# Attention plus mixture-of-experts layer on 8 cores: expert weights spread ahead of the last weighted values, the second gate's exponential as a power on GpSimd, and the second chunk weighted two experts at a time

## The edit

1. Chunk 0: the first two weight products are issued before the last weighted values. The weight products use four banks in turn in place of two, and `down` for tiles 0 to 3 and the gate and up product of tile 7 stand ahead of the last `project_out`; that of tile 8 stands behind it. VectorE weights tiles 1 to 4 in a row.
2. Gate: the top two are taken from the logits instead of from the scores. `max` replaces the separate maximum, the two largest logits are exponentiated beside the sixteen (18 columns for each of two token tiles, 36 elements a partition), and only these two are divided by the sum. For chunk 1 the exponential is `e ** lg` on GpSimd, and ScalarE's two table loads around its own exponential go away. Chunk 0 keeps ScalarE's exponential.
3. Chunk 1: the weights of two tiles are spread into one PSUM bank of 512 columns, and one VectorE instruction weights both tiles. The third pair and the fourth wait for the weighting two pairs before.
4. The final normalisation of the first two token tiles moves from VectorE to GpSimd.

```diff
--- before.py
+++ after.py
@@ -107,13 +107,14 @@
 FFN = [(c, k) for c in range(NCH) for k in range(NT)]
 ROUTED = NT - 1
 UNROUTED = 6
-WEIGHT_RING = 2
+BANK_READ = [0, 0, 0, 0, 1, 3, 4, 5]
+PAIRS = ROUTED // 2
 FFN_RING = 3
 LATE_RING = FFN_RING + 1
 FFN_TURNS = [TURNS, TURNS + 2, TURNS + 3]
 GATED_AT = {TURNS + 3: [0, 1]}
 SILUS_AT = {TURNS + 2: [0, 1], TURNS + 3: [2, 3]}
-LATE_GATES = [range(0, 5), range(5, 7), range(7, 8), range(8, 10), (), ()]
+LATE_GATES = [range(0, 5), range(5, 7), range(7, 9), (), (), ()]
 
 
 def at_least(engine, semaphore, value):
@@ -189,14 +190,14 @@
         rstd = sb("rstd", [P, 2, NPAIR, 1])
         epst = sb("epst", [P, TT, 1])
         mhalf = sb("mhalf", [P, TT, 1])
-        logit = sb("logit", [P, TT, NE])
-        nmax = sb("nmax", [P, TT, 1])
-        lg = sb("lg", [P, TT, NE])
-        ex = sb("ex", [P, TT, NE])
+        euler = sb("euler", [P, TT, NE + 2])
+        ranked = sb("ranked", [P, TT, NE + 8])
+        logit, top = ranked[:, :, 0:NE], ranked[:, :, NE:NE + 8]
+        lg = sb("lg", [P, TT, NE + 2])
+        ex = sb("ex", [P, TT, NE + 2])
         esum = sb("esum", [P, TT, 1])
         einv = sb("einv", [P, TT, 1])
-        sc = sb("sc", [P, TT, NE])
-        top = sb("top", [P, TT, 8])
+        share = sb("share", [P, TT, 2])
         topi = sb("topi", [P, TT, 8], U32)
         topf = sb("topf", [P, TT, 8])
         iota = sb("iota", [P, TT, 2, NE])
@@ -243,6 +244,7 @@
             sem("pre_done"), sem("stats_done"), sem("var_done"), sem("veps_done"), sem("rstd_done"), sem("x1_done"))
         res_done, stats2_done, var2_done, veps2_done, rstd2_done, ob_done = (
             sem("res_done"), sem("stats2_done"), sem("var2_done"), sem("veps2_done"), sem("rstd2_done"), sem("ob_done"))
+        ob_early = sem("ob_early")
         stored = sem("stored")
 
         gate_steps, lg_done, ex_done, cc_hi, cc_done = (
@@ -276,9 +278,15 @@
             bank = banks[k % LATE_RING if c > 0 else (k - EARLY) % FFN_RING]
             return bank[:, 0:CHUNK], bank[:, CHUNK:2 * CHUNK]
 
-        def weight_bank(c, k):
-
-            return [ps_z[:, 0:CHUNK], [ps_s[:, 1, BANK:BANK + CHUNK], ps_m[:, 0:CHUNK]][c]][k % WEIGHT_RING]
+        def weight_bank(k):
+
+            left, right = ps_s[:, 0, BANK:BANK + CHUNK], ps_s[:, 1, BANK:BANK + CHUNK]
+            low, first = ps_z[:, 0:CHUNK], ps_m[:, 0:CHUNK]
+            return [right, first, left, low, right, left, low, right][k - 1]
+
+        def pair_bank(p):
+
+            return [ps_m, ps_z][p % 2][:, :]
 
         def down_bank(t):
             return ps_t[:, t, 0:E]
@@ -340,7 +348,7 @@
                         swap_heads(n + 2, 0)
                         swap_heads(n + 2, 1)
                 for t in range(NPAIR):
-                    sp.wait_ge(ob_done, t + 1)
+                    sp.wait_ge(*((ob_early, t + 1) if t < TT else (ob_done, t - TT + 1)))
                     sp.dma_start(out[t * P:(t + 1) * P, :], ob[:, t, :]).then_inc(stored, 16)
                 sp.wait_ge(stored, NPAIR * 16)
 
@@ -382,6 +390,7 @@
                     masked_after(mask2, DH).then_inc(consts, 1)
                     nc.gpsimd.memset(epst[:, :, :], EPS)
                     nc.gpsimd.memset(mhalf[:, :, :], -0.5)
+                    nc.gpsimd.memset(euler[:, :, :], float(np.e))
                     nc.gpsimd.memset(sel[:, :, :].bitcast(F32), 0.0)
                     nc.gpsimd.memset(cT[:, :, :].bitcast(F32), 0.0)
                     nc.gpsimd.iota(iota[:, :, :, :], pattern=[[0, 2 * TT], [1, NE]], base=0, channel_multiplier=0,
@@ -463,8 +472,14 @@
                         if WGU_STEPS[k] == g:
                             split_expert_weights(k)
                 deviation(0, NPAIR - 1, NPAIR, var_done, NPAIR, veps_done, rstd_done)
+                pool.wait_ge(lg_done, 2)
+                nc.gpsimd.tensor_tensor(ex[:, :, :], euler[:, :, :], lg[:, :, :], ALU.pow).then_inc(ex_done, 1)
                 for t in range(NPAIR):
                     deviation(1, t, t + 1, var2_done, t + 1, veps2_done, rstd2_done)
+                    if t < TT:
+                        at_least_apart(pool, rstd2_done, t + 1, passed_pool)
+                        nc.gpsimd.tensor_scalar(ob[:, t, :], res[:, t, :], mv[:, 1, t, 0:1], rstd[:, 1, t, 0:1],
+                                                ALU.subtract, ALU.mult).then_inc(ob_early, 1)
 
             @block.tensor
             def _(pe):
@@ -679,16 +694,29 @@
                         pe.wait_ge(su_done, q + 1 - LATE_RING)
                     gate_and_up(c, k, ffn_banks(q)).then_inc(gu_done, 1)
 
-                def expert_weights(c, k):
+                def expert_weights(k):
 
                     if k == 1:
-                        pe.wait_ge(m_freed, M_OF["wT", c] + 1)
+                        pe.wait_ge(m_freed, M_OF["wT", 0] + 1)
                         pe.wait_ge(sel_steps, 2)
-                    if c == 0 and k == 2:
+                    elif k == 3:
+                        pe.wait_ge(su_done, 7)
+                    elif k == 4:
                         pe.wait_ge(z_done, GROUPS)
-                    at_least(pe, hid_done, c * ROUTED + max(k - WEIGHT_RING, 0))
-                    nc.tensor.matmul(weight_bank(c, k), sel[:, HIDDEN[k], :], cT[:, c, :], start=True,
+                    else:
+                        at_least(pe, hid_done, BANK_READ[k - 1])
+                    nc.tensor.matmul(weight_bank(k), sel[:, HIDDEN[k], :], cT[:, 0, :], start=True,
                                      stop=True).then_inc(b_done, 1)
+
+                def weights_of_two(p):
+
+                    if p == 1:
+                        pe.wait_ge(m_freed, M_OF["wT", 1] + 1)
+                    pe.wait_ge(hid_done, ROUTED + max(p - 2, 0))
+                    for i in range(2):
+                        last = nc.tensor.matmul(pair_bank(p)[:, i * CHUNK:(i + 1) * CHUNK],
+                                                sel[:, HIDDEN[2 * p - 1 + i], :], cT[:, 1, :], start=True, stop=True)
+                    last.then_inc(b_done, 1)
 
                 def down(c, k, tiles=range(TT)):
                     if k == 0:
@@ -702,7 +730,7 @@
 
                             pe.wait_ge(res_done, TT)
                     else:
-                        pe.wait_ge(hid_done, c * ROUTED + k)
+                        pe.wait_ge(hid_done, k if c == 0 else ROUTED + (k + 1) // 2)
                     for t in tiles:
                         last = nc.tensor.matmul(down_bank(t), hid[c][:, HIDDEN[k], t * P:(t + 1) * P],
                                                 wd[:, HIDDEN[k], :], start=k == 0, stop=k == NT - 1)
@@ -726,22 +754,26 @@
                         scores(turn)
                     if turn in FFN_TURNS:
                         gate_up(EARLY + FFN_TURNS.index(turn))
+                expert_weights(1)
+                expert_weights(2)
                 for part in range(V_PARTS[-1]):
                     weighted_values(GROUPS - 1, part)
 
-                for k in range(EARLY + len(FFN_TURNS), NT):
-                    gate_up(k)
-                    expert_weights(0, k - NT + 3)
-                for k in range(2):
-                    down(0, k)
-                    expert_weights(0, k + 3)
+                down(0, 0)
+                expert_weights(3)
+                expert_weights(4)
+                down(0, 1)
+                down(0, 2)
+                gate_up(7)
+                down(0, 3)
+                expert_weights(5)
                 shared(("out", NPAIR - 1))
-                for k in range(2, NT - 2):
-                    if k < ROUTED - 2:
-                        expert_weights(0, k + 3)
+                gate_up(8)
+                for k in range(4, 7):
+                    expert_weights(k + 2)
                     down(0, k)
                 shared(("xT", NPAIR - 1))
-                for k in range(NT - 2, NT):
+                for k in range(7, NT):
                     down(0, k)
                 shared(("logits", 1))
 
@@ -749,16 +781,14 @@
                     gate_up(NT + k)
                 shared(("wT", 1))
                 gate_up(NT + UNROUTED)
-                for k in range(1, 3):
-                    expert_weights(1, k)
-                for k in range(UNROUTED + 1, NT):
-                    gate_up(NT + k)
-                for k in range(3, 5):
-                    expert_weights(1, k)
-                for k in range(5):
-                    down(1, k)
-                    if k + 5 < NT:
-                        expert_weights(1, k + 5)
+                for p in range(1, 3):
+                    weights_of_two(p)
+                    gate_up(NT + UNROUTED + p)
+                down(1, 0)
+                for p in range(1, 3):
+                    weights_of_two(p + 2)
+                    down(1, 2 * p - 1)
+                    down(1, 2 * p)
 
                 for t in range(TT):
                     for k in range(ROUTED - 3, NT):
@@ -889,17 +919,15 @@
                         silu(q)
```

(117 more changed lines are left out.)

## The computation

```python
x = L0_attn_x                                   # (4, 1024, 128) f32
x = _layernorm(x + attn(x, Wq, bq, Wk, bk, Wv, bv, proj), axis=-1)   # 16 heads of 64, causal
x = _layernorm(x + ffn(x, ...), axis=-1)

# ffn, per token, E = 16 experts of width I = 64, TOP_K = 2, plus a shared expert of width 128
logits = einsum('th,eh->te', x, gate_w)
scores = softmax(logits, axis=-1)
topk_w, topk_idx = top_k(scores, 2)
combine = zeros((T, E)).at[arange(T)[:, None], topk_idx].add(topk_w)
act = silu(einsum('th,ehi->tei', x, w_gate)) * einsum('th,ehi->tei', x, w_up)
routed = einsum('tei,eih,te->th', act, w_down, combine)
shared = (silu(x @ ws_gate) * (x @ ws_up)) @ ws_down
return routed + shared
```

## Baseline

| | |
|---|---|
| median of 3 runs | 181.95 us (180.9 to 182.97) |
| profiled execution, its own time | 181.71 us |
| its span (slowest core; all 178.0 to 180.1) | 180.1 us |
| PE busy | 162.0 us, 90% |
| DVE busy | 121.2 us, 67% |
| ACT busy | 104.6 us, 58% |
| POOL busy | 82.6 us, 46% |
| share of PE in the chain that ended last | 76% |

### Its profile

The page is one execution under the profiler, slowest core; times in us unless marked ns, Lnnn a source line. Parts: engine busy times, 40 slices in busy tenths (PEclk is TensorE's granted clock), DMA queues, the critical chain, the costliest instruction groups (busy, mean ns, idle before and its releaser), DMA issues.

```text
span 180.1 us, 5382 instructions; the slowest of 8 cores (178.0 to 180.1 us)
## 1 busy us (share of the span) xinstructions
PE 162.0 (90%) x1668; PEld 118.9 (66%) x1668; DVE 121.2 (67%) x316; ACT 104.6 (58%) x250; POOL 82.6 (46%) x126
## 2 busy tenths in 40 slices
PE   5679998999999899999989999999999996898790
PEld 2346576667567766765776666678677785797690
DVE  1488978886747688574778858576884615448853
ACT  3543488785758478665846866585698805026200
POOL 7499334443725345422443578979677000100303
PEclk9999999999999999999999999999999998799998
DMA  5849983203608000370720018040000004000000
GB/s 106 232 95 233 275 303 85 71 0 78 159 13 206 21 4 0 63 177 0 172 69 0 4 36 197 5 118 5 0 4 0 4 14 102 2 0 4 18 15 29
DMA packets 15323, 13.13 MB, mean 73 GB/s; under 512 B 9280, under 2 KB 11200, under 8 KB 15296
## 3 DMA queue, kind: packets, MB, share of 16 engines
q1 hardware_dynamic: 13952, 12.27, 27.4%
q10 hardware_dynamic: 1344, 0.53, 1.1%
HBM read 4.14 MB, written 0.26 MB: 24 GB/s over the span
## 4 chain that ended last, share of the span: by engine, by line
PE 76%; issue 6%; DVE 5%; ACT 4%; DMA 3%; POOL 2%; ACTq 1%; SPq 1%; POOLq 0%; DVEq 0%
PE ps_z L606 20%; PE ps_t L586 12%; PE ps_s L554 10%; PE ps_m L474 9%; PE ps_s L532 6%; PE ps_m L618 5%; PE ps_s L474 4%; PE ps_t L707 3%; DMA raw<-w_v 3%; ACT probs L806 2%; PE ps_s L517 2%; PE ps_z L474 1%; DVE negmax L932 1%; DVE qk L916 1%; POOL split L393 1%
## 5 line engine op out<-in xcount | busy, mean ns | idle before, releaser
L354 POOL TENSOR_SCALAR probs<-probs,rinv 128x128 f32<-128x128 f32 (+7 forms) x64 | 47.6, 747 | 53.4 <-DVE rinv L938 53.4
L932 DVE TENSOR_REDUCE negmax<-ps_s 128x1 f32<-128x128 f32 (+7 forms) x64 | 48.2, 753 | 13.0 <-PE ps_s L517 12.8
L806 ACT ACTIVATE probs<-ps_s,negmax 128x128 f32<-128x128 f32 (+7 forms) x64 | 47.7, 745 | 6.0 <-DVE negmax L932 5.1
L606 PE MATMUL ps_z<-pt,v 128*64 128x256 f32 (+1 forms) x320 | 38.4, 368 | 0.5 <-DVE pt L783 0.4
L781 ACT COPY pt<-ps_t 128x384 f32<-128x384 f32 (+5 forms) x48 | 23.0, 479 | 24.7 <-PE ps_t L586 24.5
L783 DVE COPY pt<-ps_t 128x384 f32<-128x384 f32 (+5 forms) x48 | 26.5, 553 | 13.9 <-PE ps_t L586 13.9
L586 PEld LDWEIGHTS ps_t<-ident,probs 64*128 64x128 f32 x576 | 23.6, 139 | 9.4 <-issue 8.1
L586 PE MATMUL ps_t<-ident,probs 64*128 64x64 f32 x576 | 28.9, 229 | 0.1
L554 PE MATMUL ps_s<-kq 64*128 64x320 f32 (+3 forms) x96 | 26.0, 376 | 1.9 <-ACT probs L806 1.8
L606 PEld LDWEIGHTS ps_z<-pt,v 128*64 128x64 f32 x320 | 20.9, 136 | 10.1 <-issue 1.8
L554 PE MATMUL ps_s<-qk 64*128 64x320 f32 (+3 forms) x96 | 26.2, 379 | 0.4 <-ACT probs L806 0.2
(11 more groups left out here) (133 smaller groups left out, 209.3 us busy)
## 6 DMA issues: line engine op xcount, KB each, us to landing
kq<-qk SPq DMA_DIRECT2D x8, 512.0 KB, 6.2
kq<-qk SPq DMA_DIRECT2D x8, 256.0 KB, 3.6
raw<-w_gate_up SPq DMA_DIRECT2D x2, 512.0 KB, 7.3
zs<-zt SPq DMA_DIRECT2D x8, 128.0 KB, 2.4
zs<-pt SPq DMA_DIRECT2D x6, 128.0 KB, 2.4
pw<-proj SPq DMA_DIRECT2D x1, 512.0 KB, 7.7
wd<-w_down SPq DMA_DIRECT2D x1, 512.0 KB, 6.3
raw<-w_qk SPq DMA_DIRECT2D x1, 384.0 KB, 6.6
```

Of the source, the lines that this page charges most:

```text
L354: nc.gpsimd.tensor_scalar(row, row, rinv[:, h, g % RING:g % RING + 1], SCALE, ALU.mult, ALU.mult).then_inc(probs_done, 1)
L606: last = nc.tensor.matmul(ps_z[h * DH:(h + 1) * DH, i0 * P:2 * P], v[:, kt, cols], pt[:, h, gm % 2, kt, i0:2, :].rearrange("p i q -> p (i ...
L806: nc.scalar.activation(probs[:, h, g % RING, 0:w], score_tile(g, h), ACT.Exp, bias=negmax[:, h, g % RING:g % RING + 1], accum_out=rowsum[: ...
L932: nc.vector.tensor_reduce(negmax[:, h, g % RING:g % RING + 1], score_tile(g, h), AX.X, ALU.max, negate=True).then_inc(max_done, 1)
```

## Forecast, written ahead of the run

The prediction took one chain through TensorE to bound the last 40 us. It summed 1.0 us to the logits, 0.5 us at the gate and 1.6 us in the last stretch: 181.95 - 3.1 = 178.8 us, range 177.0 to 181.8.

## Timing with the edit

The kernel now needs 1.3% more time.

The changed kernel took 184.69 us (median of 4 runs, 184.29 to 184.99) against 182.46 us before (4 runs), a ratio of 1.013 with a 95% interval of 1.0079 to 1.018: slower by over a per cent, where 178.8 us, 3.1 us faster, had been forecast. The profiled execution took 184.88 us; its cores span 181.8 to 183.3 us, those before 178.0 to 180.1.

What follows compares the result with a forecast made beforehand.

Steps and rivals of the forecast that it cites:

- The size of the power: Chunk 1's gate: the GpSimd power takes about 2 us for 36 elements; TensorE's 0.78 us wait shrinks, winning 0.5 us.
- What hides it: Chunk 1's gate: index search, cast and hits on VectorE hide the power of about 2 us for the most part.
- The other side: Chunk 1's gate: power over 6 us holds TensorE's ring about 4 us more; about 184 us, chance 0.13.
- The projection 0.4 us sooner: Projection of z: more down products fit into the wait for z's transfers, so it begins about 0.4 us sooner.
- Less work ahead of the row transpose: Between projection and logits: less TensorE work stands ahead of the row transpose, whose input was ready; another 0.6 us won.
- Pairs and the closed-up last stretch, 1.6 us: Last stretch: four wide weightings and two norms fewer on VectorE let TensorE run nearly closed up; 1.6 us won.
- The tail behind the last product: Behind TensorE's last products: this stretch stays unchanged.

## Review

### Why the prediction was wrong

The change was forecast to win 3.1 us and lost 2.2 us. The main cause of the loss is the exponential of chunk 1's gate as a power on GpSimd: it takes 6.14 us for 36 elements a partition, where ScalarE takes 0.23 us for the same ones. With it put back on ScalarE and all else changed, the kernel took 178.98 us against 181.77 us before (ratio 0.9805); with this power (over 32 elements, 5.44 us) as the only change to the kernel before, 187.97 us against 181.87 us (ratio 1.0366). The gate is the step that turns the logits into the weights of the experts; chunk 1 is the second half of the core's rows.

1. **The size of the power: wrong, and the step that failed.** The prediction took 0.56 us for one element, put about 2 us for 36 and counted a gain of 0.5 us for that stage. One row gives one number for two unknowns, a fixed part and a part per element, and the prediction in effect called the row mostly fixed. Measured were 0.56 us for 1 element, 1.02 for 4, 5.44 for 32 and 6.14 for 36: about 0.4 us fixed and 0.16 us per element. The range from "all fixed" (0.56 us) to "all per element" (20 us) should have been the starting point, with the spread of the forecast made from it.

2. **What hides it: overstated.** The prediction said that VectorE's gate work which needs no exponential (the index search, the cast and the hits) would cover it for the most part. This work ends 1.0 us after the power begins, so that is all the cover there is. With the power over 4 elements alone (1.02 us, the exponentials of the sum left out) VectorE just had no wait. The full power left it waiting 5.22 us, and TensorE 5.45 us in place of 0.78 us. By that, even the 2 us of the forecast would have held VectorE for about 1 us, an estimate (2 less 1.0 us).

3. **The other side: right in mechanism, incomplete in price.** The prediction named this very case as its strongest rival, a power of over 6 us for which TensorE, with its ring of PSUM banks full, waits about 4 us more, at about 184 us, and gave slower by over 1% a chance of 0.13. The wait came, at 4.7 us more than before. What the price left out is the granted clock: after a wait of 5.45 us it was 0.50, and twelve products took 2.90 us in place of 1.76. When the wait was filled with products of zeros the clock stayed at 1.00, the twelve took 1.75 us, and the stretch from the logits to the last product fell from 19.7 to 20.7 us (by core) to 18.4 us. The times, 183.6 us against 181.77 before (ratio 1.0104, against 1.013 unfilled), go the same way but are not clear of noise.

4. **The projection 0.4 us sooner: wrong.** From the weighted values to the projection it took 8.39 us before and 8.35 us after. In the changed kernel TensorE stood ready and waited 1.74 us for z, the input of the projection, to land. The prediction had put the landing of z 0.4 us ahead of the start of the projection, from a row of 3.2 us from issue to landing. In the changed kernel z lands 8.35 us behind the start of the weighted values, just when the projection began before, so there was nothing to take.

5. **Less work ahead of the row transpose: right.** Forecast 0.6 us, measured 0.76 us between the projection and the logits (6.97 to 6.21 us) on cores at a granted clock of 1.00. On the slowest core before this stretch took 8.40 us, as its clock was 0.80 there.

6. **Pairs and the closed-up last stretch, 1.6 us: right in size.** With the power short or gone, the stretch from the transposed weights to the last product takes 7.8 us against 9.5 us before, 1.7 us less. The transposed weights come 0.7 us sooner after the logits with the short power and 0.2 us sooner with ScalarE's exponential, where 0.5 us had been counted. Together with point 5 that is 3.2 us in the trace with the short power and 2.6 us with ScalarE's exponential. So the forecast of 178.8 us came close to what the change gives without the long power (178.98 and 179.22 us measured), in part by luck: the 0.4 us of point 4 were not there, and other terms came out larger. The part of it due to the pairs alone, to the norms moved to GpSimd and to the fewer gate steps was not taken apart. The tail behind the last product was unchanged, as forecast (4.74 us before, 4.69 us after).

It was also tried whether the place of the wait was at fault and not its length. With VectorE waiting only after all nine gated tiles the kernel still took 184.28 us against 181.77: the transposed weights need the power wherever it is waited for, came just 0.9 us sooner, and TensorE's 3.69 us wait ahead of them brought the half clock again. With that wait filled with products of zeros as well it took 182.76 us against 181.87, still not below the kernel before. From the logits to the last product the later place was worth 0.8 to 0.9 us, and the clock held at 1.00 about 2.3 us. Length is the cause; the clock, and to a lesser degree the place, decide how much of it shows.

One thing the forecast did not look at stays open. In the profile before, two of eight cores, among them the slowest, ran the projection at a lower clock (3.45 and 3.50 us in place of 2.02). With the power alone added it was one core of eight (3.22 us), and in the six kernels with the new order none of 48. So the new order may also spare some executions this 1.4 us; no run tried that by itself.

### What to carry to other kernels

Before an operation moves to another engine, measure it at two sizes there; one row at one element does not tell what thirty-six cost, and where only one exists, forecast from "all fixed" to "all per element". Then ask for how long the engine that waits has other work, here 1.0 us, and what that wait does to TensorE: here the long wait was paid once by itself and again by the lower granted clock behind it. A faulty piece inside a bundle can hide a good one: with the power alone undone, 1.3% slower became about 2% faster.

### What the runs showed of the hardware

- A power on GpSimd took about 0.4 us and 0.16 us more for each float32 element of a partition (0.56, 1.02, 5.44 and 6.14 us for 1, 4, 32 and 36), and within 0.01 us the same on all cores of the changed kernel. The Trainium skill, "GPSIMD Engine Reference", section "Elementwise — side-by-side cycle accounting", puts a two-input add at about 2.6 cycles per element. No run here swept the add; at the 1.2 GHz of the same section of the Trainium skill 2.6 cycles are about 2 ns per element, an estimate, and the power's measured 160 ns are some 70 times that.
- TensorE's granted clock was 0.50 (1.2 GHz) behind waits of 5.45, 3.69 and 5.83 us, and 1.00 behind waits of 0.78 to 0.88 us and, in the changed kernel, of 1.74 us. In the kernel before, waits of 1.72 and 1.75 us shortly ahead of the projection were followed by 0.55 and 0.52 on cores 0 and 2, and by 1.00 on core 4 after the same 1.75 us. Filled with bf16 products of zeros, the waits of 5.45 and 3.69 us left it at 1.00.
- The same projection of z took 3.45 and 3.50 us on two cores of the kernel before and 2.02 us on the six others of that execution; over the projection and the work up to the logits the granted clock was 0.80 on the slowest core and 1.00 on core 4. Why those two cores had the lower clock was not tried.
